# Query and key projection and head norm taken for two heads at once, with a copy that moves them to the layout of the passes

**Trace summary.** How to read it: one execution, slowest core, us unless ns; L and a number is a source line. 1 busy time by engine, 2 the same in 40 slices (tenths; PEclk the granted TensorE clock), 3 DMA queues, 4 the chain that set the end, 5 groups by cost and what they waited for, 6 DMA issues and landing times.

```text
span 9770.7 us, 84599 instructions; the slowest of 8 cores (9743.4 to 9770.7 us)
## 1 busy us (share of the span) xinstructions
PE 6138.7 (63%) x24848; PEld 2588.0 (26%) x25195; DVE 3086.6 (32%) x4523; ACT 1679.6 (17%) x3441; POOL 241.6 (2%) x354
## 2 busy tenths in 40 slices
PE   2222225788898888998889983455455554555536
PEld 1111113333343333333334441121111111111112
DVE  0000004222222222222222224444444444534464
ACT  2333330000000000000000001122212112121211
POOL 0000000000000000000000000000000000000000
PEclk6555555899999999889999996555555555555567
DMA  1000000222222222212212210000000000000012
GB/s 39 0 1 0 0 0 0 35 35 35 35 35 35 35 35 35 35 30 32 31 30 32 32 24 10 0 5 2 4 5 0 5 5 0 5 0 1 0 12 49
DMA packets 146694, 172.58 MB, mean 18 GB/s; under 512 B 60514, under 2 KB 126690, under 8 KB 144226
## 3 DMA queue, kind: packets, MB, share of 16 engines
q0 software_dynamic: 140256, 149.80, 10.7%
q1 hardware_dynamic: 6018, 17.35, 0.5%
HBM read 308.39 MB, written 8.39 MB: 32 GB/s over the span
## 4 chain that ended last, share of the span: by engine, by line
PE 45%; DVE 16%; DMA 15%; ACT 11%; issue 10%; another core or an unknown queue 2%; DVEq 1%; ACTq 1%; POOLq 0%; POOL 0%; SPq 0%; PEldq 0%
PE psA L871 40%; DMA w1b<-w 7%; DMA w2b<-w 7%; ACT tanh_bf L871 6%; PE psB L871 5%; DVE mcols L871 4%; ACT PT L871 2%; DVE qraw L871 2%; DVE rowT L871 2%; DVE xA L871 1%; DVE tb L871 1%; ACT rowT L871 1%; DVE mtmp L871 1%; DVE mcol L871 1%
## 5 line engine op out<-in xcount | busy, mean ns | idle before, releaser
L871 PE MATMUL psA<-xS,w1b 128*128 128x512 bf16 x8027 | 1830.4, 388 | 304.6 <-DMA w1b<-w 295.0
L871 PE MATMUL psA<-hbuf,w2b 128*128 128x512 bf16 x8028 | 1825.6, 387 | 142.3 <-DVE hbuf L871 73.5
L871 PEld LDWEIGHTS psA<-xS,w1b 128*128 128x128 bf16 x8192 | 811.0, 100 | 1309.3 <-issue 449.7
L871 PEld LDWEIGHTS psA<-hbuf,w2b 128*128 128x128 bf16 x8192 | 808.5, 99 | 1159.6 <-issue 298.6
L871 PE MATMUL psA<-tanh_bf,AT_s 128*128 128x1 bf16 x2047 | 334.4, 163 | 1047.9 <-ACT tanh_bf L871 1047.9
L871 DVE TENSOR_SCALAR hbuf<-psA,b1c 128x512 bf16<-128x512 f32 x512 | 384.5, 751 | 1735.0 <-PE psA L871 1684.2
L871 ACT ACTIVATE tanh_bf<-psA,c_f 128x1 bf16<-128x1 f32 x2047 | 539.5, 264 | 840.7 <-PE psA L871 840.7
L871 ACT ACTIVATE hbuf<-psA,b1c 128x512 bf16<-128x512 f32 x512 | 351.7, 687 | 1595.7 <-PE psA L871 1569.1
L871 ACT ACTIVATE PT<-psA 128x512 bf16<-128x512 f32 (+3 forms) x448 | 308.3, 688 | 1308.0 <-PE psA L871 1302.0
L871 PEld LDWEIGHTS psA<-tanh_bf,AT_s 128*128 128x128 bf16 x2047 | 212.8, 104 | 1170.4 <-issue 1170.4
L871 PE MATMUL psB<-brow_r,ones_rb 1*128 1x512 bf16 x128 | 75.7, 592 | 586.3 <-ACT brow_r L871 538.2
(11 more groups left out here) (152 smaller groups left out, 4531.4 us busy)
## 6 DMA issues: line engine op xcount, KB each, us to landing
w1b<-w POOLq DMA_DIRECT2D x128, 512.0 KB, 5.3
w2b<-w POOLq DMA_DIRECT2D x128, 512.0 KB, 5.4
xA<-xT SPq DMA_DIRECT2D x8, 1024.0 KB, 17.8
out<-ost SPq DMA_DIRECT2D x8, 1024.0 KB, 12.3
wqb<-WqT POOLq DMA_DIRECT2D x16, 128.0 KB, 3.2
wkb<-WkT POOLq DMA_DIRECT2D x16, 128.0 KB, 3.3
wvb<-WvT POOLq DMA_DIRECT2D x16, 128.0 KB, 3.2
wub<-WuT POOLq DMA_DIRECT2D x16, 128.0 KB, 2.8
```

Of the source, the lines that this page charges most:

```text
L871: ins = getattr(eng_obj, method)(*args, **kw)
```

**Starting point.**

- time, median of 2 runs: 10002.92 us (9728.5 and 10277.35)
- the profiled execution: time, span: 9772.27 us, 9770.7 us
- TensorE matmul busy: 6138.7 us (63%)
- VectorE busy: 3086.6 us (32%)
- ScalarE busy: 1679.6 us (17%)
- mean granted clock of TensorE, slowest core: 0.724
- in 8000 to 8400 us (attention): matmul, VectorE, ScalarE busy: 205.90, 184.86, 78.44 us of 400

**Computes.**

```python
k = (x @ Wk.T).reshape(b, t, h, s)      # t = 2048, e = 1024, h = 16, s = 64
q = (x @ Wq.T).reshape(b, t, h, s)
v = (x @ Wv.T).reshape(b, t, h, s)
k = _ln(k, kln_w, kln_b)                # over the 64 entries of each head
q = _ln(q, qln_w, qln_b)
dot = jnp.einsum('bqhs,bkhs->bhqk', q, k) * scalefactor   # then causal mask,
attn = jax.nn.softmax(dot, axis=-1)                       # softmax,
out = jnp.einsum('bhqk,bkhs->bqhs', attn, v).reshape(b, t, e)
return out @ Wu.T
```

**Patch.** q and k of both heads of a group are projected together with 128 output rows. Sums over each half come from a matmul with a 128x2 mask, the statistics are two rows instead of one, and a 2x128 selector spreads them. The result, `Qpair`, is copied by two DMAs (64 rows of 4 KB each) into the tiles of each head, on partitions 0 to 63. The passes of both heads follow.

```diff
-        for hl in range(2):
-            h = 2 * g + hl
-            for which in ("q", "k"):
...
-                        E("tensor", "matmul", bank(b)[0:64, :],
-                          wbuf[:, dk, hl * 64:(hl + 1) * 64], xS[:, dk, lo:lo + TS],
...
-                    E("tensor", "matmul", psA[0:1, lo:lo + TS], ones_b[0:64, :],
-                      qbf[:, lo:lo + TS], start=True, stop=True,
...
-                E("vector", "tensor_scalar", dsts[0:64, :], tb, wcol, bcol,
-                  ALU.mult, ALU.add, w=(("mB", V("mB")), ("hap", V("hap"))),
-                  s=("qap" if which == "q" else "kap"))
+        for which in ("q", "k"):
...
+                    E("tensor", "matmul", bank(b), wbuf[:, dk, :],
+                      xS[:, dk, lo:lo + TS],
...
+            E("scalar", "activation", q2pb, qraw, AF.Square,
+              w=(("qev", V("qev")), ("smm", V("smm"))), s="sq2")
+            E("vector", "tensor_copy", out=qpb, in_=qraw,
+              w=(("qev", V("qev")), ("smm", V("smm"))), s="qcb")
...
+                E("tensor", "matmul", psB[0:2, lo:lo + TS], mskb,
+                  qpb[:, lo:lo + TS], start=True, stop=True,
...
+            E("vector", "tensor_scalar_mul", rowT, psB[0:2, :], 1.0 / 64,
...
+                E("tensor", "matmul", bank(q2), selm, brow_r[:, lo:lo + TS],
+                  start=True, stop=True,
...
+            E("vector", "tensor_scalar", Qpair, Qpair, wcol, bcol,
+              ALU.mult, ALU.add, w=(("mB", V("mB")), ("hap", V("hap"))),
+              s="qap")
+            for hl2 in range(2):
+                E("sync", "dma_start", out=dst0[hl2][0:64, :],
+                  in_=Qpair[hl2 * 64:(hl2 + 1) * 64, :],
+                  w=((("qap", V("qap")), ("mB", V("mB"))) if hl2 == 0 else ()),
+                  s="qdl", n=16)
+            if which == "k":
+                E("vector", "memset", Kh[0][64:65, :], 1.0, s="kap")
+                E("vector", "memset", Kh[1][64:65, :], 1.0, s="kap")
+        qdl_t = V("qdl")
+        for hl in range(2):
+            h = 2 * g + hl
...
-                      w=((("qap", qap_t), ("kap", kap_t), ("lda", lda_t),
+                      w=((("qdl", qdl_t), ("lda", lda_t),
```

More of the change, by code:

```diff
@@ L43, in build @@
     WvT_d = din("WvT", [D, D]); WuT_d = din("WuT", [D, D])
-    qlw_d = din("qlw", [64, 1]); qlb_d = din("qlb", [64, 1])
-    klw_d = din("klw", [64, 1]); klb_d = din("klb", [64, 1])
+    qlw_d = din("qlw", [128, 1]); qlb_d = din("qlb", [128, 1])
+    klw_d = din("klw", [128, 1]); klb_d = din("klb", [128, 1])
+    selm_d = din("selm", [2, 128], BF16)
+    mskb_d = din("mskb", [128, 2], BF16)
     WrT_d = din("WrT", [D, D]); WkfT_d = din("WkfT", [D, D]); WvfT_d = din("WvfT", [D, D])
@@ L67, in build @@
     row1 = place("row1", [1, T], F32, ROW1)
-    brow_m = place("brow_m", [1, T], BF16, ROW0)
-    brow_r = place("brow_r", [1, T], BF16, ROW0 + 4096)
+    brow_m = place("brow_m", [2, T], BF16, ROW0)
+    brow_r = place("brow_r", [2, T], BF16, ROW0 + 4096)
     brow_g = place("brow_g", [1, T], BF16, ROW1)
-    rowT = place("rowT", [1, T], F32, ROW1)
+    rowT = place("rowT", [2, T], F32, ROW1)
     g8 = place("g8", [8, T], F32, G8_OFF)
@@ L91, in build @@
     mukS = mplace("mukS", [128, 8], F32)
-    qlwS = mplace("qlwS", [64, 1], F32); qlbS = mplace("qlbS", [64, 1], F32)
-    klwS = mplace("klwS", [64, 1], F32); klbS = mplace("klbS", [64, 1], F32)
+    qlwS = mplace("qlwS", [128, 1], F32); qlbS = mplace("qlbS", [128, 1], F32)
+    klwS = mplace("klwS", [128, 1], F32); klbS = mplace("klbS", [128, 1], F32)
     qlw8, qlb8 = qlwS, qlbS
+    selm = place("selm", [2, 128], BF16, W_OFF + 21760)
+    mskb = place("mskb", [128, 2], BF16, W_OFF + 22016)
     assert mo[0] <= 212832, mo[0]
@@ L139, in build @@
     PT = place("PT", [128, T], BF16, A_OFF + 20608)
[L140 to L143, removed]
+    qraw = place("qraw", [128, T], F32, A_OFF + 24704)
+    qpb = place("qpb", [128, T], BF16, A_OFF + 32896)
+    q2pb = place("q2pb", [128, T], BF16, A_OFF + 36992)
+    Qpair = place("Qpair", [128, T], BF16, A_OFF + 41088)
     aout = [place(f"aout{h}", [64, T], BF16, A_OFF + 45184 + h * 4096) for h in range(2)]
@@ L495, in build @@
     E("sync", "dma_start", out=identB, in_=ident_d, s="lda", n=16)
+    E("sync", "dma_start", out=selm, in_=selm_d, s="lda", n=16)
+    E("sync", "dma_start", out=mskb, in_=mskb_d, s="lda", n=16)
     lda_t = V("lda")
@@ L538, in build @@
         mark(f"attn_heads_g{g}")
+        mark(f"g{g}_proj")
+        for which in ("q", "k"):
+            wbuf = wqb[p] if which == "q" else wkb[p]
+            dst0 = Qh if which == "q" else Kh
+            wcol = qlw8 if which == "q" else klwS
+            bcol = qlb8 if which == "q" else klbS
+            for nt in range(NT):
+                b = nt % 2
+                lo = nt * TS
+                for dk in range(NCH):
+                    E("tensor", "matmul", bank(b), wbuf[:, dk, :],
+                      xS[:, dk, lo:lo + TS],
+                      start=(dk == 0), stop=(dk == NCH - 1),
+                      w=((("qev", max(0, V("qev") - 1)), ("vev", V("vev")),
+                          ("aev", V("aev")))
+                         if dk == 0 else ()),
+                      s=("qmm" if dk == NCH - 1 else None))
+                E("scalar", "activation", qraw[:, lo:lo + TS], bank(b),
+                  AF.Copy, w=(("qmm", V("qmm")), ("qcb", V("qcb")),
+                              ("hvr", V("hvr"))), s="qev")
+            E("scalar", "activation", q2pb, qraw, AF.Square,
+              w=(("qev", V("qev")), ("smm", V("smm"))), s="sq2")
+            E("vector", "tensor_copy", out=qpb, in_=qraw,
+              w=(("qev", V("qev")), ("smm", V("smm"))), s="qcb")
+            for nt in range(NT):
+                lo = nt * TS
+                E("tensor", "matmul", psB[0:2, lo:lo + TS], mskb,
+                  qpb[:, lo:lo + TS], start=True, stop=True,
+                  w=((("qcb", V("qcb")), ("sq2", V("sq2")),
+                      ("hvm", V("hvm")), ("lda", lda_t),
+                      ("vev", V("vev")), ("aev", V("aev"))) if nt == 0 else ()))
+                E("tensor", "matmul", psA[0:2, lo:lo + TS], mskb,
+                  q2pb[:, lo:lo + TS], start=True, stop=True,
+                  s=("smm" if nt == NT - 1 else None))
+            rowS = qraw[0:2, :]
+            E("vector", "tensor_scalar_mul", rowT, psB[0:2, :], 1.0 / 64,
+              w=(("smm", V("smm")), ("hrs", V("hrs")), ("rlw", V("rlw"))),
+              s="hvm")
+            E("vector", "tensor_scalar_mul", rowS, psA[0:2, :], 1.0 / 64,
+              s="hvm")
+            E("vector", "tensor_copy", out=brow_m, in_=rowT,
+              w=(("hbc", V("hbc")), ("rlb", V("rlb"))), s="hmw")
+            E("vector", "tensor_mul", rowT, rowT, rowT)
+            E("vector", "tensor_sub", rowS, rowS, rowT)
+            E("vector", "tensor_scalar_add", rowS, rowS, EPS, s="hvr")
+            E("scalar", "activation", rowT, rowS, AF.Ln,
+              w=(("hvr", V("hvr")),))
+            E("scalar", "activation", brow_r, rowT, AF.Exp,
+              scale=-0.5, s="hrs")
+            hlw_t = V("hrs")
+            for nt in range(NT):
+                lo = nt * TS
+                q2 = 4 + 2 * (nt % 2)
+                E("tensor", "matmul", bank(q2), selm, brow_r[:, lo:lo + TS],
+                  start=True, stop=True,
+                  w=(("hrs", hlw_t), ("hmw", V("hmw")), ("lda", lda_t),
+                     ("hap", max(0, V("hap") - 1))))
+                E("tensor", "matmul", bank(q2 + 1), selm, brow_m[:, lo:lo + TS],
+                  start=True, stop=True, s="hbc")
+                E("vector", "tensor_tensor", Qpair[:, lo:lo + TS],
+                  qpb[:, lo:lo + TS], bank(q2 + 1), ALU.subtract,
+                  w=(("hbc", V("hbc")), ("qdl", V("qdl"))))
+                E("vector", "tensor_tensor", Qpair[:, lo:lo + TS],
+                  Qpair[:, lo:lo + TS], bank(q2), ALU.mult, s="hap")
+            E("vector", "tensor_scalar", Qpair, Qpair, wcol, bcol,
[9 more added lines that the diff above has]
+                E("vector", "memset", Kh[1][64:65, :], 1.0, s="kap")
@@ L539, in build @@
+        qdl_t = V("qdl")
         for hl in range(2):
             h = 2 * g + hl
-            mark(f"h{g}_{hl}_proj")
-            for which in ("q", "k"):
[L543 to L550, removed]
-                        E("tensor", "matmul", bank(b)[0:64, :],
-                          wbuf[:, dk, hl * 64:(hl + 1) * 64], xS[:, dk, lo:lo + TS],
[L553 to L566, removed]
-                    E("tensor", "matmul", psA[0:1, lo:lo + TS], ones_b[0:64, :],
-                      qbf[:, lo:lo + TS], start=True, stop=True,
[L569 to L604, removed]
-                E("vector", "tensor_scalar", dsts[0:64, :], tb, wcol, bcol,
-                  ALU.mult, ALU.add, w=(("mB", V("mB")), ("hap", V("hap"))),
-                  s=("qap" if which == "q" else "kap"))
-                if which == "k":
```

(22 more changed lines are left out.)

**Effect.** The kernel now needs 5.6% less time.

In some executions of either kernel one die or both run at a lower granted clock and take some per cent longer; these are left out of every comparison of times here, and each profile is read on a core whose die ran without it. The changed kernel takes 0.9435 of the time before, 95% interval 0.9389 to 0.948: 5.7% faster. The lowest times are 9144.64 us after and 9718.9 us before, 574 us apart.

What follows compares the result with a forecast made beforehand. One serial chain of projection and norm was taken to bound the kernel; 8 x (80.4 - 5) = 603 us off 9772 and 9728 us gives 9169 and 9126, forecast 9145 us, range 9060 to 9330 us.

Steps and rivals of the forecast that it cites:

- the second head's block, 80.4 us: Second head's q projection start to k's ones-row memset end: serial, no other engine work; 80.4 us leaves each of 8 groups.
- Same price at double width: Projection and norm block: instruction time goes with columns, not rows, so the block at 128 rows takes about as long.
- strongest way to end not faster: Long one-piece steps and projection: 128 rows cost twice 64, merged block some 160 us, nothing saved, total about 9810 us.
- The copy, 5 us a group: After the norm: q's copy hidden under k's block, k's on the path; net 5 us, one 1.78 us memset leaving the path.
- The bound of 10.6 us: Two 256 KB copies of k, one behind the other, each at the 5.3 us of a 512 KB load.
- The sum 8 x (80.4 - 5) = 603 us: Whole kernel, 8 groups: each loses the 80.4 us block and gains net 5 us, 603 us less.
- The smaller risk: Passes: a TensorE clock that changes there, worth perhaps 10 us per group either way.
- two starting times: Kernel times before the change, 9772 and 9728 us, from which the forecast took 603 us to give 9169 and 9126.

**Why the prediction was right, and which terms were off.**

The time fell because each of the 8 attention groups now executes one serial block of projection and head norm for two heads where it executed two. Run a second time, the 128-row block added 74.6 us to a group; the 64-row block of the second head, set directly behind that of the first, is worth 73.8 us (mean of 8 groups). 8 x 73.0 = 584 us is what the groups became shorter, and 574 us what the lowest times fell, 9718.9 to 9144.64 us.

- *What bounds it.* The prediction read the second head's block, 80.4 us, as serial work on the path that leaves in each group. This was right, and it carried the result: block for block, with the copy, a group lost 76.0 us on core 5, where the prediction had 80.4 - 5 = 75.4. The average shares hide it: in attention TensorE was busy 206 of 400 us, VectorE 185 and ScalarE 78, and none was the limit; the chain of waits was.
- *Same price at double width.* The prediction took it that a block of 128 rows costs what one of 64 does, from the rows of an add and an eviction (688 against 679 ns, 597 against 590 ns). Right: square 1910 ns at either width, cast 1227 against 1219 ns, statistics 2279 ns for one row or two. The Trainium skill ("TensorE: Matmul & The Clock Gate", section "Back-to-back issue gap") lists a matmul's cost by its free dimension N, not by how much of the array it fills. The trace agrees: at a granted clock of 1.00, the 2.4 GHz level, 32 q projection matmuls of 512 columns took 7.07 us with 64 output rows before and 7.07 us with 128 after.
- *The other side.* Its strongest way to end not faster, wide rows at twice the price and about 9810 us, was refuted: a 128-row block executed a second time cost 74.6 us, not 160.
- *The copy, 5 us a group.* It was named and its place was right: q hidden, k on the path. It measured 4.3 us from the end of the apply to the landing, since both copies of 256 KB land within 3.7 us of the issue, less than one load of 512 KB from HBM in 5.3 us. Against two VectorE instructions that write the tiles directly, with the memsets moved under the projection of k, it costs 3.5 us a group. The bound of 10.6 us for copies one behind the other did not come about.
- *The term that was missing.* The sum 8 x (80.4 - 5) = 603 us let nothing but the copy work against the gain; the period fell by 73.0 us, not 75.4. It passed over two waits, on `qdl` and `kap`, that the change adds to the score matmuls of pass B. Both have long been fulfilled there, and they still cost 1.7 us a pass, 3.4 us a group, 27 us in all: with them left out the group took 325.5 us instead of 328.9. They could be read in the full diff, though no row of the kernel before priced them. The smaller risk, a clock that changes in the passes and is worth 10 us per group, did not show: the passes read on core 5 ran at a granted clock of 0.50, the 1.2 GHz level, before and after.
- *What was taken as one.* The 80.4 us mix two things, and they are one block: the 16 blocks of core 5 take 76.5 to 80.8 us, in the mean 77.5 for first heads and 79.7 for second heads. A first head's 32 q projection matmuls run at a granted clock of 1.00 and take 7.07 us. Those of a second head start at 0.50, behind the passes, and take 8.4 to 9.9 us; the changed kernel has only the 7.07 us ones. 5.2 us of it come from the order alone: with both heads' blocks side by side, and still four 64-row blocks, the group took 396.8 us instead of 401.9, because the next projection runs under the end of the block before it.
- *The number.* That the lowest time, 9144.64 us, falls on the forecast of 9145 us is luck. The forecast lay between 9169 and 9126 us, two results of the same sum from two starting times. The sum took off 603 us where 574 us came off, and the lowest time before was 9718.9 us.

The sum from runs: 5.2 (order) + 74.6 (one block) - 3.5 (copy, against writing the tiles directly) - 3.4 (waits) = 72.9 us a group; measured 73.0. That the two agree to 0.1 us is partly luck, since single blocks scatter by more. One source of that is TensorE's clock: 32 projection matmuls that started at the 1.2 GHz level took anything from 8.4 to 9.9 us.

**What to carry to other kernels.**

When a chain of dependent steps over thin tiles bounds a stage, widen the tile so that one pass of the chain serves two units: from 64 to 128 rows and from one row of statistics to two, the chain kept its length. Look for what the wider layout needs in exchange (here a move to partitions 0 to 63), and put it where a later chain covers it; where it can't be covered, a VectorE write to the other partitions was cheaper than the DMA, once VectorE had nothing else to do there. Count the waits that a change adds to instructions executed hundreds of times, keep one wait at the start of the stage instead, and where one must stay, put it ahead of the wait that blocks, which brings back a part of its cost.

**What the hardware showed that was not expected.**

**A fulfilled wait costs TensorE about 0.1 us.** Chain of waits, core 5, from an exp to the score matmul behind it. Kernel before (two waits):

```profile
6725.54 0.61 ACT PT L871
6726.15 0.14 issue
6726.28 0.60 PE psA L871
```

Changed kernel (four waits, the two fulfilled ones behind the blocking one):

```profile
6793.37 0.61 ACT PT L887
6793.98 0.35 issue
6794.33 0.60 PE psA L887
```

0.21 us more for two waits. It holds for all 64 such hand-overs of core 5: their idle time is 47.2 us before and 60.8 us after. The kernel writes every wait as a `wait_ge` call of its own ahead of the matmul. The Trainium skill ("Perfetto Trace Analysis", section "Identifying Dependency Chains") says that an instruction that waits for several engines may get semaphore instructions of their own inserted before it, which would make each added wait an instruction in TensorE's stream; the measured 0.1 us apiece fits, and the page gives no price. Placing the two added waits ahead of the blocking one brought back some 1.5 of the 3.4 us a group.

**A third value of the granted clock.** The two core-5 profiles differ by 623 us and the kernels by 574 to 584. Most of the rest lies in the gated feed-forward of layer 1, which the diff doesn't touch. Stretches of its last projections, core 5: us, PE busy, PEld busy, DVE busy, ACT busy, POOL busy, PEclk, DMA share, GB/s. Kernel before:

```profile
9500.00:9600.00 100.00, 97.43 (x383) 39.45 (x382) 54.04 (x79) 10.15 (x17) 9.62 (x11) 0.85 0.31 30
```

Changed kernel:

```profile
8870.00:8990.00 120.00, 112.69 (x489) 43.56 (x488) 64.20 (x93) 21.13 (x31) 12.23 (x14) 0.99 0.32 31
```

The 0.85 is a mean: from 9560 to 9600 us the same view gives 0.81, neither of the two levels 0.50 and 1.00. The matmuls over `kact` had a median of 435 ns in the kernel before and of 379 ns in the changed kernel. From the start of the last group to the end the kernel before took 973.4 us on core 5 and the kernel with the order alone changed 940.6 us, 32.8 us less, of which the order explains 5.2. The Trainium skill ("TensorE: Matmul & The Clock Gate", section "Seeing it yourself") tells of a limiter that takes a die to 13/16 of the clock, 0.8125, once three of its cores run dense matmuls; the 0.81 agrees with that value. But the expert layers, dense on all 8 cores, ran at a mean of 0.93 to 0.96 on core 5 of both kernels, so the load alone did not set it here. What did is open.
